# Self- and cross-attention joined into one pipeline, and cross-attention's scores made with the keys in rows

## The edit

The two calls become one block. Self-attention's tiles run as before. In the last tiles of self-attention each engine also does the first inputs of cross-attention: the norm's roots for 24 tiles are taken at tile 26, and those of the other 8 at tile 4 of cross-attention. Cross-attention has buffers of its own. Its scores are made twice. Once in bf16 with queries in rows, which VectorE reads straight from PSUM for the maxima alone. Once in f32 with keys in rows, in the place and order that the exponent reads; the turning by TensorE and ScalarE's copy of the scores are left out. For this ScalarE writes the queries eight times, each masked to one head of either half, and casts them to bf16. The core of the diff:

```diff
+def self_and_cross_attention_phase(nc, ctx, c, name):
...
+    CTX_RING, V_RING, DUOS = 3, 3, 3
...
+    EARLY, LATE = slice(0, 24), slice(24, NT)
...
+    a_KX, a_prob = sb("a_KX", [P, 2, 2, H // 2, S]), sb("a_prob", [P, 2, H, S])
+    QT, KT, QT16 = sb("c_QT", [P, DUOS, W]), sb("c_KT", [P, DUOS, W]), sb("c_QT16", [P, DUOS, W], BF16)
+    KX, QX = sb("c_KX", [P, 2, 2, H // 2, S], BF16), sb("c_QX", [P, 3, 2, H // 2, S])
+    cs, cT = sb("c_cs", [P, CTX_RING, 2, P]), sb("c_cT", [P, W])
+    ropes, cstats = sb("c_ropes", [P, 4, W]), sb("c_cstats", [P, 2, 6])
...
+            def rough(n):
                 d, t = divmod(n, 2)
                 pe.wait_ge(s["kx"], n + 1)
-                pe.wait_ge(s["proj_sb"], 2 * d + 2)
+                pe.wait_ge(s["q16"], d + 1)
                 if n >= 1:
-                    pe.wait_ge(s["softened"], n)
+                    pe.wait_ge(s["tops"], n)
+                else:
+                    pe.wait_ge(a["softened"], NT)
                 for b in range(2):
                     for half in range(2):
                         rows = slice(half * S, half * S + S)
-                        last = nc.tensor.matmul(ps[b * S:(b + 1) * S, half, :], QT[rows, d % 2, t * P + b * S:t * P + (b + 1) * S],
+                        last = nc.tensor.matmul(ps[b * S:(b + 1) * S, half, :], QT16[rows, d % DUOS, t * P + b * S:t * P + (b + 1) * S],
                                                 KX[rows, n % 2, b, :, :], start=True, stop=True)
-                last.then_inc(s["scores"], 1)
-
-            def turn_probs(n):
-                pe.wait_ge(s["softened"], n + 1)
+                last.then_inc(s["rough"], 1)
+
+            def scores(n):
+                d, t = divmod(n, 2)
+                pe.wait_ge(s["proj_sb"], 2 * d + 2)
+                pe.wait_ge(s["qx"], n + 1)
                 if n >= 1:
                     pe.wait_ge(s["pT_sb"], n)
+                else:
+                    pe.wait_ge(a["pT_sb"], NT)
+                for b in range(2):
+                    for e in range(2):
+                        for half in range(2):
+                            rows = slice(half * S, half * S + S)
+                            out = ps[e * S:e * S + S, TURNED + half, :].rearrange("p (j b q) -> p b j q", b=2, q=S)[:, b, :, :]
+                            nc.tensor.matmul(out, KT[rows, d % DUOS, t * P + b * S:t * P + (b + 1) * S],
+                                             QX[rows, n % 3, b, e:H // 2:2, :], start=(b == 0), stop=False)
+                pe.wait_ge(s["tops"], n + 1)
                 for j in range(PAIRS):
-                    nc.tensor.matmul(ps[:, TURNED + j // 4, (j % 4) * P:(j % 4 + 1) * P], prob[:, n % 2, 2 * j:2 * j + 2, :], ident,
-                                     is_transpose=True, start=(j % 4 == 0), stop=False)
-                pe.wait_ge(s["tops"], n + 1)
-                for h in range(H):
-                    j, rows = h // 2, slice(h % 2 * S, h % 2 * S + S)
-                    last = nc.tensor.matmul(ps[rows, TURNED + j // 4, (j % 4) * P:(j % 4 + 1) * P],
-                                            top[:, n % 2, h:h + 1].to_broadcast([P, S]), ident16[:, :], start=False, stop=(h % 8 >= 6))
+                    for e in range(2):
+                        last = nc.tensor.matmul(ps[e * S:e * S + S, TURNED + j // 4, (j % 4) * P:(j % 4 + 1) * P],
+                                                C["top"][:, n % 2, 2 * j + e:2 * j + e + 1].to_broadcast([P, S]), ident16[:, :],
+                                                start=False, stop=(j % 4 == 3))
                 last.then_inc(s["pT_ps"], 1)
 
...
+                    turn_out(n - 1, a, A)
+                if n + 2 < NT:
+                    a_scores(n + 2)
+                if n == NT - 2:
+                    rough(0)
+                if n % 2 == 1:
+                    if d < D:
+                        a_values(d)
+                    else:
+                        values(d - D)
+                if n >= 1:
+                    project_out(n - 1, a, A, "a_wo")
+                if n % 2 == 0:
+                    if d < D:
+                        a_project_in(d)
+                    else:
+                        project_in(d - D)
+                weigh(n, a, A)
+            rough(1)
+            for n in range(NT):
+                d = n // 2 + 2
+                scores(n)
                 if n % 2 == 0 and d < D:
                     columns_of(d)
                 if n >= 1:
-                    turn_out(n - 1)
+                    turn_out(n - 1, s, C)
+                else:
+                    turn_out(NT - 1, a, A)
                 if n + 2 < NT:
-                    scores(n + 2)
+                    rough(n + 2)
                 if n % 2 == 1 and d < D:
                     values(d)
                 if n >= 1:
-                    project_out(n - 1)
+                    if n == 1:
+                        pe.wait_ge(a["out_read"], D)
+                    project_out(n - 1, s, C, "c_wo")
+                else:
+                    project_out(NT - 1, a, A, "a_wo")
                 if n % 2 == 0 and d < D:
                     project_in(d)
-                weigh(n)
-            turn_out(NT - 1)
-            project_out(NT - 1)
+                weigh(n, s, C)
+            turn_out(NT - 1, s, C)
+            project_out(NT - 1, s, C, "c_wo")
 
...
-            def exponent(n):
+                nc.scalar.copy(C["xT"][:, :], ps[:, IN, 0:W]).then_inc(s["xT_sb"], 1)
+                nc.scalar.copy(cT[:, :], ps[:, IN, W:2 * W]).then_inc(s["cT_sb"], 1)
+
+            def queries_cast(d):
+                act.wait_ge(s["proj_sb"], 2 * d + 2)
+                if d >= DUOS:
+                    act.wait_ge(s["rough"], 2 * (d - DUOS) + 2)
+                nc.scalar.copy(QT16[:, d % DUOS, :], QT[:, d % DUOS, :]).then_inc(s["q16"], 1)
+
+            def queries_widened(n):
+                d, t = divmod(n, 2)
+                act.wait_ge(s["proj_sb"], 2 * d + 2)
+                if n >= 3:
+                    act.wait_ge(s["pT_ps"], n - 2)
+                for j in range(H // 2):
+                    last = nc.scalar.activation(QX[:, n % 3, :, j, :], QT[:, d % DUOS, t * P:(t + 1) * P].rearrange("p (b s) -> p b s", s=S),
+                                                ACT.Copy, scale=k("halfmask")[:, j:j + 1])
+                last.then_inc(s["qx"], 1)
+
...
-                nc.scalar.copy(aoT[:, n % 2, :], ps[:, PV, 256:256 + P]).then_inc(s["aoT_sb"], 1)
-
-            columns_of(0)
...
+            def root(n, tiles):
+                act.wait_ge(variances, n)
+                nc.scalar.activation(rstd[:, tiles], rstd[:, tiles], ACT.Sqrt).then_inc(roots, 1)
...
+            for n in range(NT):
+                d = n // 2 + 2
+                exponent(n, s, C, scale)
+                if n >= 1:
+                    turned_out(n - 1, s, C)
+                else:
+                    turned_out(NT - 1, a, A)
                 if n % 2 == 0 and d < D:
                     columns_of(d)
-                if n >= 1:
-                    turned_out(n - 1)
-                if cross and n + 2 < NT:
-                    keep_scores(n + 2)
-                if not cross and n % 2 == 0 and d < D:
-                    project_in(d)
-            turned_out(NT - 1)
+                if n + 2 < NT:
+                    queries_widened(n + 2)
+                if n % 2 == 1 and d < D:
+                    queries_cast(d)
+                if n == 4:
+                    root(2, LATE)
+            turned_out(NT - 1, s, C)
 
...
-            def soften(n):
-                if not cross:
-                    dve.wait_ge(s["scores"], n + 1)
-                    if n == 0:
-                        dve.wait_ge(c["relbias_in"], 16)
-                    if n >= 2:
-                        dve.wait_ge(s["pT_ps"], n - 1)
-                    nc.vector.tensor_tensor(prob[:, n % 2, :, :], ps[:, 0:2, :].rearrange("p a (h q) -> p (a h) q", q=S),
-                                            c["relbias"][:, :, :], ALU.add).then_inc(s["softened"], 1)
-                dve.wait_ge(s["softened"], n + 1)
+            def row_tops(n):
+                dve.wait_ge(s["rough"], n + 1)
                 if n >= 2:
                     dve.wait_ge(s["pT_ps"], n - 1)
-                nc.vector.tensor_reduce(top[:, n % 2, :], prob[:, n % 2, :, :], AX.X, ALU.max, negate=True).then_inc(s["tops"], 1)
-
...
+            def variance(tiles):
+                dve.wait_ge(a["measured"], tiles.stop)
+                nc.vector.tensor_scalar(rstd[:, tiles], moments[:, tiles, 1], LN_EPS, None, ALU.add).then_inc(variances, 1)
+
+            def inverse_of_root(n, tiles):
+                dve.wait_ge(roots, n)
+                nc.vector.reciprocal(rstd[:, tiles], rstd[:, tiles]).then_inc(inverses, 1)
+                dve.wait_ge(inverses, n)
...
-                if n % 2 == 0 and cross and d + 1 < D:
+                    residual((n - 3) // 2, a, a["based"])
```

(222 more changed lines are left out.)

242 lines of the change are left out of this document (101 added, 141 removed).

## The program it belongs to

```python
def proj(W, b):                                  # self-attention
    y = x @ W.T + b
    return y.reshape(B, S, N_HEADS, D_K).transpose(0, 2, 1, 3)
Q, K, V = (proj(Wq, bq), proj(Wk, bk), proj(Wv, bv))
scores = jnp.einsum('bhqd,bhkd->bhqk', Q, K) / math.sqrt(D_K)
scores = scores + _rel_bias_matrix(rel_bias, S)[None]
attn = jax.nn.softmax(scores, axis=-1)
out = jnp.einsum('bhqk,bhkd->bhqd', attn, V)
out = out.transpose(0, 2, 1, 3).reshape(B, S, D_MODEL)
return out @ Wo.T + bo
...
q = _rope(q, T_q)                                # cross-attention, k and v from ctx
k = _rope(k, T_k)
attn = jnp.einsum('bhqd,bhkd->bhqk', q, k) * SCALE
attn = jax.nn.softmax(attn, axis=-1)
```

## Where the time went without the edit

| what | value |
|---|---|
| median of 3 runs | 1646.48 us (1645.88 to 1647.9) |
| the profiled execution: its time, its span | 1649.7 us, 1647.8 us |
| busy share of the span: TensorE, VectorE, ScalarE, GpSimd | 88%, 67%, 55%, 18% |
| end of the last weighing in self-attention | 200.0 us |
| first and last weighing of cross-attention start | 237.25 us, 417.12 us |

### Its profile

One profiled execution on the slowest core, in us unless ns is written; L12 is line 12 of the kernel. 1 busy time (PEld: TensorE's weight loads), 2 busy tenths in 40 slices (PEclk: granted clock), 3 DMA queues, 4 the chain that ended last, 5 costly groups with the idle time before them and its releaser, 6 DMA issues. The chain is left out here.

```text
span 1647.8 us, 31853 instructions
## 1 busy us (share of the span) xinstructions
PE 1450.9 (88%) x12530; PEld 884.9 (54%) x12530; DVE 1111.1 (67%) x2357; ACT 908.5 (55%) x1249; POOL 302.8 (18%) x278
## 2 busy tenths in 40 slices
PE   7999879999799788988888858999999999999962
PEld 4666547776566343433334335566666666666541
DVE  4666556665332788998899873445667777676778
ACT  2333223444354688987888765445565665656423
POOL 3333233433000211101110012111211121110101
PEclk9999979999799799999999989999999999999995
DMA  4000000000000100000000001322222222222210
GB/s 164 2 2 2 2 21 14 12 12 2 1 1 1 52 1 1 1 1 1 1 1 1 4 11 30 72 66 55 65 61 71 59 60 65 69 62 55 66 47 16
DMA packets 41010, 50.75 MB, mean 31 GB/s; under 512 B 9248, under 2 KB 23200, under 8 KB 40480
## 3 DMA queue, kind: packets, MB, share of 16 engines
q1 hardware_dynamic: 40576, 48.06, 11.4%
q10 hardware_dynamic: 288, 0.67, 0.2%
HBM read 13.04 MB, written 2.10 MB: 9 GB/s over the span
## 5 line engine op out<-in xcount | busy, mean ns | idle before, releaser
L1602 DVE TENSOR_TENSOR l_px<-psum,l_share 128x1024 f32<-128x1024 f32 x64 | 78.3, 1224 | 158.0 <-PE psum L1318 103.2
L1460 ACT ACTIVATE l_prob<-psum,l_bias 128x1024 f32<-128x1024 f32 x64 | 71.3, 1114 | 174.0 <-PE psum L1295 174.0
L1307 PE MATMUL psum<-l_XT,l_A 128*128 128x256 f32 x512 | 126.8, 392 | 3.3 <-ACT l_XT L1475 3.1
L1290 PE MATMUL psum<-l_th,l_XT 128*128 128x512 f32 x256 | 124.1, 607 | 3.0 <-DVE stream L1609 2.1
L1354 PE MATMUL psum<-l_px,l_N 128*128 128x256 f32 x512 | 124.1, 386 | 1.8 <-ACT l_r L1501 1.8
L1318 PE MATMUL psum<-l_prob,l_X 128*128 128x512 f32 x256 | 122.9, 603 | 0.0
L1583 DVE TENSOR_REDUCE l_top<-psum 128x8 bf16<-128x1024 f32 x64 | 78.1, 1220 | 41.3 <-PE psum L1369 41.2
L811 PE MATMUL psum<-f_projX,f_kT 64*128 64x512 f32 x256 | 75.3, 666 | 34.7 <-DVE f_frac L1065 19.4
L1354 PEld LDWEIGHTS psum<-l_px,l_N 128*128 128x128 f32 x512 | 94.0, 191 | 19.0 <-issue 4.7
L1307 PEld LDWEIGHTS psum<-l_XT,l_A 128*128 128x128 f32 x512 | 94.3, 194 | 15.1 <-ACT l_XT L1475 3.6
L1065 DVE TENSOR_TENSOR f_frac<-psum,f_whole 128x1024 f32<-128x1024 f32 x80 | 97.9, 1224 | 2.7
(11 more groups left out here) (301 smaller groups left out, 3193.3 us busy)
## 6 DMA issues: line engine op xcount, KB each, us to landing
l_share<-l_recip SPq DMA_DIRECT2D x512, 64.0 KB, 2.0
early_weights<-in_weights SPq DMA_DIRECT2D x1, 2405.0 KB, 11.4
c_cs<-in_ctx SPq DMA_DIRECT2D x16, 128.0 KB, 2.2
f_qf<-in_l_mats SPq DMA_DIRECT2D x1, 2048.0 KB, 7.5
out<-l_normed SPq DMA_DIRECT2D x16, 128.0 KB, 2.0
l_craw<-in_ctx SPq DMA_DIRECT2D x15, 128.0 KB, 2.3
late_weights<-in_weights SPq DMA_DIRECT2D x1, 1089.0 KB, 11.1
relbias<-in_relbias ACTq DMA_DIRECT2D x1, 512.0 KB, 5.4
```

Of the source, the lines that this page charges most:

```text
L1290: nc.tensor.matmul(ps[:, SC + n, :], XT[:, q % 3, k, :, :], th[:, q % 2, k, 8 * n:8 * n + 8, :], start=True, stop=False)
L1307: last = nc.tensor.matmul(ps[:, at + j // 2, (j % 2) * 256:(j % 2 + 1) * 256], A[:, QB * k + j, :], XT[:, q % 3, :, 1, :], start=True, sto ...
L1460: nc.scalar.activation(prob[:, b % 4, :, :], ps[:, SC:SC + 2, :], ACT.Exp, bias=bias[:, b:b + 1]).then_inc(s["exped"], 1)
L1602: nc.vector.tensor_tensor(px[:, q % 2, :, k, :], ps[:, GA:GA + 2, :].rearrange("p a (h s) -> p (a h) s", s=S), share[:, (b // 2) % 2, b % ...
```

## Timing with the edit

The edit saved 1.7% of the run time.

The changed kernel took 1619.14 us (median of 4 runs, 1617.4 to 1621.34) where the kernel before took 1646.18 us (4 runs). The ratio is 0.9828, 95% interval 0.9815 to 0.9841. Measured once more, beside the last experiments, it took 1616.92 us against 1648.73 us, ratio 0.9815 (0.9798 to 0.9831). The profiled execution took 1618.73 us, with a span of 1616.9 us against 1647.8.

A forecast was written before the change was run, and what follows sets the result against it. TensorE was taken to bound both attentions once each runs, with the filling and emptying between them as the other part. The sum was 1646.5 - 22 - 9.5 = 1615 us, with 1605 to 1626 holding it 8 times in 10.

The forecast's parts named there:

- 22 us at the boundary: Between last self-attention and first cross-attention weighing: of 37.2 us, 15 us of TensorE work and waits stay, 22 us go.
- 9.5 us in cross-attention's tiles: Cross-attention's tiles: pairs of 11.45 instead of 12.03 us, put at 9.5 us over 16 pairs.
- the filling costs TensorE 15 us: Under the last self-attention tiles: inputs of two pairs, 3.3 us each, 5.3 us up to first weighing, 3 us waits.
- 3 us for new waits: Filling at the boundary: 3 us allowed because first rough scores wait for GpSimd's keys and ScalarE's cast.
- put at 1.2 us a tile: Cross-attention's f32 scores on TensorE: 1.09 us, in twice as many matmuls, so taken as 1.2 us a tile.
- put at 0.3 us: Cross-attention's added rough bf16 scores on TensorE: an estimated 0.3 us a tile, a quarter of f32's plus overhead.
- 0.7 was forecast: TensorE in cross-attention: turning gone, f32 scores kept, rough scores added; 0.7 us less work a tile.
- forecast of 11.45 us for a pair: A pair of cross-attention tiles: 11.45 instead of 12.03 us, since not all of TensorE's saving comes through.
- three places: Cross-attention: output copy waits behind the exponent, input copies behind the output copy with projections waiting, values meet the rope.
- The way to slower: Cross-attention: widenings of 0.65 us make ScalarE the bound at 7.1 us a tile; 35 us lost, about 1659 us; slower 0.03.
- 0.28 us assumed: ScalarE in cross-attention: eight widenings a tile at 0.28 us, like its 128x128 copy, make 2.2 us and fit.

The follow-up runs named there:

- second profiled execution: The changed kernel with nothing altered, measured and profiled once more beside the run with the clearing moved: 1616.92 us against 1648.73 us, ratio 0.9815.

## Looking back

### Why the prediction was right, and where it was off

The forecast was 1615 us, from 22 us at the boundary and 9.5 us in cross-attention's tiles; the kernel took 1619.1 us, and 1616.9 us when measured again, against 1646.2 and 1648.7 before. The mechanism was the forecast one; several of its terms were off, and part of the agreement is luck.

**Main cause.** The larger part of the gain is that cross-attention's pipeline is filled under self-attention's last tiles. Before, 37.2 us passed between the last weighing of one and the first of the other. The time of the span fell by 20.6 us up to the first cross-attention weighing (24.0 us in the second profiled execution), and with the join alone, the scores left as before, the kernel took 1627.5 us against 1648.9: 21.35 us less. The smaller part is the new scores: a pair of tiles went from 12.03 to 11.38 us, 9.6 us from the first to the last weighing; with these scores alone, in two blocks, the kernel took 1638.0 us, 10.9 us less.

The forecast did not price one thing that the join took away: the clock in the gap. First the kernel before, with the same scores of one tile in the gap and behind it, then the stretch of the changed kernel in which the filling stands now:

```profile
core 0: us, PE busy (x) PEld busy (x) DVE busy (x) ACT busy (x) POOL busy (x), PEclk, DMA share, GB/s
...
200.00:237.20 37.20, 21.68 (x121) 12.57 (x119) 17.45 (x47) 8.95 (x14) 10.28 (x8) 0.68 0.08 22
...
219.09 1.98 PE L208 MATMUL psum<-c_KX,c_QT 64*64 64x512 f32 x8 [4.95 <-POOL c_KX L494]
...
234.30 1.09 PE L208 MATMUL psum<-c_KX,c_QT 64*64 64x512 f32 x8
```

```profile
187.00:216.70 29.70, 26.81 (x359) 19.34 (x354) 21.39 (x62) 15.09 (x42) 10.36 (x8) 1.00 0.05 15
```

Before, TensorE stood still for long in the gap and the granted clock (PEclk) was 0.68 of 2.4 GHz on average, so that most of the filling ran at 1.2 GHz; under self-attention's last tiles the same filling ran at 2.4 GHz. With each row of the gap put at the time that the same form takes at full clock, TensorE's work there would be some 6 us shorter. That is an estimate from the rows, and no run separates this part from the rest of the gain.

**The boundary, 22 us forecast, 20.6 and 24.0 in two traces.** The step was: the filling costs TensorE 15 us under the join, of which 3 us for new waits. The term was mis-sized, and one cost was missing. The filling costs less: from tile 27 to 31 self-attention takes 24.35 us instead of 18.44, and from there to the first cross-attention weighing 7.65 us instead of 38.35, so 24.8 us are saved and the filling costs 37.2 - 24.8 = 12.4 us. What was not in the sum is the clearing of the new value buffer. Before, it lay in the gap, where nobody waited for it. The change puts it ahead of a division on VectorE at tile 24, and TensorE, which was busy for 97% of the 64 us before, waits 1.68 us for the divided output. In this execution the clock then fell to half for 6.8 us. The weighings of tiles 24 and 26 lie 15.7 us apart; with the clearing at the very start, where wait and fall are gone from the trace, they lie 11.3 us apart. So the two take back 4.3 us. In the second execution of the changed kernel there was the wait and no fall, and 1.75 us were taken back. The step that failed is the allowance "3 us for new waits": it looked for them at the rough scores alone. There TensorE stands 1.14 us at tile 30, about what was allowed with the smaller waits behind it (0.49 us for a rope, 0.99 us for a division); the wait for the division behind the clearing was overlooked, and nothing in the forecast stood for the clock. That the sum came near all the same is luck: a filling put 2.6 us too dear stands against a loss that was left out, of 1.75 us or 4.3.

The Trainium skill, page "TensorE: Matmul & The Clock Gate", section "HAM oscillation — how this bites in real kernels", says that a long enough idle gap of TensorE between matmuls puts the engine back to its lower clock, so that the next work starts slow. The gap between the two blocks before agrees: TensorE stood still for 4.95 us up to 219.09 us, the clock fell to half within that, at 217.5 us, and the scores that followed took 1.98 us instead of 1.09. The falls at tile 24 are not explained by that: there the wait was 1.68 us, TensorE had worked again for 1.6 us in one execution and 1.1 us in the other when the clock fell, and the same wait was passed twice at full clock. What decides it stays open.

**Cross-attention's tiles, 9.5 us forecast, 9.6 measured.** The total is right through terms that were off in both directions, and that they cancel is luck. The f32 scores with keys in rows were put at 1.2 us a tile and take no more than before, 1.09 us busy. The rough scores were put at 0.3 us and take 0.41. So TensorE's work falls by 1.09 - 0.41 = 0.68 us a tile, where 0.7 was forecast. The sum had a slip: 16 pairs at 12.03 - 11.45 = 0.58 us make 9.3 us and not 9.5. A pair gained 0.65 us. The forecast of 11.45 us for a pair left 11.45 - (12.03 - 2 x 0.7) = 0.82 us for waits of TensorE, at three places. They are there: the output copy behind the exponent 0.24 us, the input copies behind it some 0.27 us (the input projections start 0.60 us after the output's, before it was 0.33), the values behind the rope 0.15 us, together 0.66 us. One pair in the changed kernel's timeline shows them:

```profile
289.85 3.77 POOL L682 TENSOR_TENSOR c_KX<-c_KT,const 128x1024 bf16<-128x1024 f32 x2
...
291.67 2.29 DVE L485 TENSOR_SCALAR stream<-stream,moments,rstd 128x128 f32<-128x128 f32 x2
...
292.52 1.02 ACT L408 ACTIVATE c_probT<-psum 128x1024 f32<-128x1024 f32 x1 [1.09 <-PE psum L270]
...
293.10 0.41 PE L248 MATMUL psum<-c_KX,c_QT 64*64 64x512 bf16 x4
293.44 0.26 ACT L414 COPY c_aoT<-psum 128x128 f32<-128x128 f32 x1
293.59 0.39 ACT L384 COPY c_xT<-psum 128x256 f32<-128x256 f32 x1
...
293.75 0.49 PE L297 MATMUL psum<-early_weights,c_aoT 128*128 128x128 f32 x2 [0.24 <-ACT c_aoT L414]
293.85 0.40 ACT L385 COPY c_cT<-psum 128x256 f32<-128x256 f32 x1
...
294.35 0.67 PE L224 MATMUL psum<-c_xT,early_weights 128*128 128x256 f32 x2
...
296.25 1.11 PE L283 MATMUL psum<-c_V,c_probT 128*64 128x18 f32 x32
...
299.70 1.09 PE L233 MATMUL psum<-early_weights,c_cT 128*64 128x128 f32 x16 [0.15 <-DVE c_ropes L506]
```

TensorE's output projection at 293.75 waits 0.24 us for ScalarE's copy, which starts only when the exponent is done. The projections of the inputs start at 294.35. The values' projection at 299.70 waits 0.15 us for VectorE's rope. With the input copies and projections put ahead of the output's, the pair fell to 11.13 us. So of the turning's 2 x 1.09 us a pair, 0.82 us went to the rough scores and 0.66 us to waits; that leaves 0.70, and 0.65 us came through.

**The way to slower, not taken.** It needed widenings of 0.65 us each. Eight take 2.45 us, 0.31 us each, against 0.28 us assumed. ScalarE is busy in 72% of the stretch, so its work as a whole doesn't set the pace; the order of its copies costs the waits above.

**The time against the sum.** The trace's terms (20.6, 9.6 and 0.7 us) make 30.9 us of span. The medians differ by 27.0 us in one measurement and 31.8 us in the other. Half of the spread lies in the kernel before, which took 1646.2 us in the first measurement and 1648.7 in the second. On the side of the changed kernel, 2.2 us apart, the clock's fall, worth 2.6 and 1.1 us and there in some executions only, is one possible cause; that it is the cause wasn't shown.

### What to carry to other kernels

Where two pipelines of a kernel stand one behind the other, look at the time between the last core step of one and the first of the other, not at the busy shares: 37.2 us stood there, and 24.8 us of it could be had without touching the inner loop. Look at the granted clock in that stretch too: work that stands in a gap may run at half clock (scores of one tile 1.98 us instead of 1.09 here) and gets cheaper when it moves under other work. What used to lie in such a gap for nothing (clearing a buffer, loading a table) gets a price when the gap closes; put it where its engine has nothing to do yet, not ahead of a step that the bounding engine waits for. Work taken from the bounding engine comes through only as far as the copies that feed it keep up, so price the order of the feeding engine too: here less than a third of the turning's time came through.

### What the runs showed of the hardware

A wait of 1.68 us in a TensorE stream that had been 97% busy for 64 us was followed by a stretch at half clock in two executions of four: 6.8 us of it, worth 2.6 us, and 3.4 us of it, worth 1.1 us. The clock fell 1.6 and 1.1 us after TensorE had taken up work again.

In the kernel before, the clock fell at 200.4 us, at the end of self-attention, where TensorE's longest wait in the 15 us before had been 1.02 us (it was busy for 84% of them).

The staging of two tiles on VectorE (f32, SBUF to SBUF) takes 2.29 us in the pair shown above, where one instruction of the form took 0.38 us on average before. It starts at 291.67 us while GpSimd writes the keys (289.85 to 293.62 us) and ends at 293.96. In another pair its first instruction, read alone, takes 2.03 us, from 223.43 to 225.46, and GpSimd's keys ended at 225.39. The Trainium skill, page "SBUF — State Buffer", section "SBUF: two separate sides", says that some VectorE instructions and GpSimd's take a shared pair of ports as an exclusive lock, and that the one that comes second stands still for the whole instruction of the other. The trace agrees: the instruction ends 0.07 us after GpSimd's. It cost nothing in the pair shown: VectorE caught up and stood idle for 1.64 us, waiting for TensorE, before its next division at 297.41 us.

Four bf16 matmuls of 64x64 by 512 columns took 0.41 us, where four in f32 took 1.09 us: a factor of 2.7, where the forecast had taken a quarter of the time plus some overhead. Eight f32 matmuls of 256 columns took the same 1.09 us as four of 512.
